# A fused layer on one core: another order of the first transfers, another form of the first norm's roots, a stage for the sigmoid, and a new merge of the stage lists

## What was changed

The loads of the head are issued in another order, and three rows of biases get a semaphore of their own, on which the first use of them waits. In the `stats` stage of the first norm, POOL raised eight values (two norms, four tiles) to the power -0.5 in one instruction; now it takes the four of the attention's norm first and signals, then the four of the other norm, in a power of its own. The sigmoid of beta leaves the `roots` stage for a stage `betas` at the head of the list `solve keys`, before `lengths`; the semaphore that released both now comes after the square root, and DVE waits for beta right where it reads it. `MERGE` is written anew (only its first line is shown here of each; later ones differ too: in the new one, for example, stages of the `state` chain of the first half, number 71, stand between the projections of the second half, 57 and 58).

```diff
--- before.py
+++ after.py
@@ -118,7 +118,7 @@
 
 
 def solve_keys(t):
-    return [("lengths", t), ("roots", t), ("keys", t)]
+    return [("betas", t), ("lengths", t), ("roots", t), ("keys", t)]
 
 
 def by_pool(a, i):
@@ -203,31 +203,32 @@
 
 
 MERGE = """
-    1 2 0*2 1*2 2 1 2 3 5 4 5 2 5*2 3 5*4 4 5*6 6 5 6 5 6*2 5 6*11 5*2 6 9 6*2 9 3 6 7 10 3 7 4 10 7*2 17 7*2 4
...
+    1 2 0*2 1*2 2*2 3 5 2 4 1 3 5*3 4 5*10 6 5 6 3 5 6*2 5 6*5 5 6*3 5 3 9 4 6*2 4 9 7 6*2 7 6 7*2 6 7*2 6 7*2
...
 """
 
 
@@ -347,7 +348,7 @@
         rstd = sb("rstd", [5 * NQ, 2, QT_])
         shifted = sb("shifted", [5 * NQ, QT_])
         more = sb("more", [NQ, QT_])
-        halves = sb("halves", [2 * QT_])
+        halves = sb("halves", [QT_])
         YN = sb("YN", [2, QT_, C])
         scratch_t = sb("scratch", [1024])
         scratch = scratch_t[:, :]
@@ -415,6 +416,7 @@
 
         x_in = [sem(f"x_in{q}") for q in range(NQ)]
         consts_in = sem("consts_in")
+        rows_in = sem("rows_in")
         w_in_in = sem("w_in_in")
         w2_in = sem("w2_in")
         w1_in = [sem(f"w1_in{i}") for i in range(W1_SLOTS)]
@@ -452,6 +454,7 @@
         added = sem("added")
         keys_ready = sem("keys_ready")
         length2_ready = sem("length2_ready")
+        betas_ready = sem("betas_ready")
         roots_ready = sem("roots_ready")
         kt_copied = sem("kt_copied")
         kt_ready = sem("kt_ready")
@@ -473,7 +476,8 @@
         dve_done = sem("dve_done")
         act_done = sem("act_done")
 
-        N_SMALL = 8
+        N_SMALL = 5
+        N_ROWS = 3
 
         def quad(t, q):
             return t[:, q * QT_:(q + 1) * QT_, :]
@@ -575,19 +579,22 @@
 
         @block.sync
         def _(sp):
-            for b in range(NB):
-                sp.dma_start(x_rows(0, b), x_dram(residual, 0, b)).then_inc(x_in[0], 16)
-            sp.dma_start(wfc, w_fc).then_inc(consts_in, 16)
-            sp.dma_start(wproj, w_proj).then_inc(consts_in, 16)
-            sp.dma_start(gain[:, :], ln_g.rearrange("(c o) -> c o", o=1)).then_inc(consts_in, 16)
-            sp.dma_start(shift[:, :], ln_b.rearrange("(c o) -> c o", o=1)).then_inc(consts_in, 16)
-            sp.dma_start(b1_rows[0:NE * FC, :], b1.rearrange("e (c p) -> (e c) p", p=P)).then_inc(consts_in, 16)
-            sp.dma_start(b2_rows[0:NE, :], b2).then_inc(consts_in, 16)
-            sp.dma_start(b2_rows[NE:NV, :], b2[0:NV - NE, :]).then_inc(consts_in, 16)
-            sp.dma_start(b_out[0:1, :], bo.rearrange("(o c) -> o c", o=1)).then_inc(consts_in, 16)
-            for q in range(1, NQ):
+            def fetch_x(q):
                 for b in range(NB):
                     sp.dma_start(x_rows(q, b), x_dram(residual, q, b)).then_inc(x_in[q], 16)
+
+            fetch_x(0)
+            sp.dma_start(wfc, w_fc).then_inc(consts_in, 16)
+            sp.dma_start(gain[:, :], ln_g.rearrange("(c o) -> c o", o=1)).then_inc(consts_in, 16)
+            fetch_x(1)
+            sp.dma_start(shift[:, :], ln_b.rearrange("(c o) -> c o", o=1)).then_inc(consts_in, 16)
+            sp.dma_start(wproj, w_proj).then_inc(consts_in, 16)
+            sp.dma_start(b1_rows[0:NE * FC, :], b1.rearrange("e (c p) -> (e c) p", p=P)).then_inc(consts_in, 16)
+            fetch_x(2)
+            fetch_x(3)
+            sp.dma_start(b2_rows[0:NE, :], b2).then_inc(rows_in, 16)
+            sp.dma_start(b2_rows[NE:NV, :], b2[0:NV - NE, :]).then_inc(rows_in, 16)
+            sp.dma_start(b_out[0:1, :], bo.rearrange("(o c) -> o c", o=1)).then_inc(rows_in, 16)
             for e in range(NE):
                 sp.dma_start(w2[:, e, :, :], W2[e].rearrange("(c p) d -> p c d", p=P)).then_inc(w2_in, 16)
             at = 0
@@ -668,16 +675,19 @@
                 if kind == "stats":
                     what, q = s[1:]
                     n = stats_no[s]
-                    rows = 2 if what == "Y" else 1
                     mean, var = mv[:, n, :, 0], mv[:, n, :, 1]
                     pool.wait_ge(var_ready, n + 1)
+
+                    def power(i, scale, shift):
+                        link(pool.tensor_scalar(var_eps[:, n % 2, i, :], var, scale, shift, ALU.mult, ALU.add))
+                        return pool.tensor_tensor(rstd[:, n, i, :], var_eps[:, n % 2, i, :], halves[:, :], ALU.pow)
+
                     if what == "Y":
 
-                        pool.tensor_scalar(var_eps[:, n % 2, 1, :], var, 1.0 + EPS, EPS * EPS, ALU.mult, ALU.add)
-                    link(pool.tensor_scalar(var_eps[:, n % 2, 0, :], var, EPS, 1.0, ALU.add, ALU.mult))
-                    pool.tensor_tensor(rstd[:, n, 0:rows, :].rearrange("p a i -> p (a i)"),
-                                       var_eps[:, n % 2, 0:rows, :].rearrange("p a i -> p (a i)"),
-                                       halves[:, 0:rows * QT_], ALU.pow).then_inc(rstd_ready, 1)
+                        power(1, 1.0 + EPS, EPS * EPS).then_inc(rstd_ready, 1)
+                        link(power(0, 1.0, EPS))
+                    else:
+                        power(0, 1.0, EPS).then_inc(rstd_ready, 1)
                     if what != "F":
                         link(pool.tensor_scalar(shifted[:, n, :], mean, -1.0, None, ALU.mult))
                         pool.wait_ge(rstd_ready, n + 1)
@@ -820,6 +830,8 @@
                       .then_inc(full(s), 1)
                 elif kind == "bias2":
                     f, n = s[1:]
+                    if f == n == 0:
+                        pe.wait_ge(rows_in, 16 * N_ROWS)
                     wait_used(pe, ("turn", "w", f, n))
                     wb = take(s)
                     for i in range(QT_):
@@ -1049,11 +1061,17 @@
                         last = act.activation(hidM[:, kk % 2, c, :], ZB[kk % 2][:, c * P:(c + 1) * P], ACT.Relu,
                                               bias=b1_cols[:, bass.ds(bias[k % LOADED], 1), c])
                     last.then_inc(z_used[kk % 2], 1)
+                elif kind == "betas":
+                    t = s[1]
+                    for i in range(BLK):
+                        wait_used(act, ("project", t, i))
+                    if t:
+                        act.wait_ge(keys_ready, t)
+                    act.activation(beta[:, :, :], qkvb[:, t, :, 3 * C:PW], ACT.Sigmoid).then_inc(betas_ready, 1)
                 elif kind == "roots":
                     t = s[1]
                     act.wait_ge(length2_ready, t + 1)
-                    act.activation(kn[:, 1, :, :], kn[:, 0, :, :], ACT.Sqrt)
-                    act.activation(beta[:, :, :], qkvb[:, t, :, 3 * C:PW], ACT.Sigmoid).then_inc(roots_ready, 1)
+                    act.activation(kn[:, 1, :, :], kn[:, 0, :, :], ACT.Sqrt).then_inc(roots_ready, 1)
                 elif kind == "keys":
                     t = s[1]
                     act.wait_ge(keys_ready, t + 1)
@@ -1331,6 +1349,7 @@
                         return a.rearrange("p j (h o) -> p j h o", o=1).to_broadcast([P, BLK, H, D])
 
                     link(dve.tensor_tensor(k4, k4, over_row(kn[:, 2, :, :]), ALU.mult))
+                    dve.wait_ge(betas_ready, t + 1)
                     link(dve.tensor_scalar(kn[:, 0, :, :], beta[:, :, :], -1.0, None, ALU.mult))
                     dve.tensor_tensor(nkb[:, t, :, :].rearrange("p j (h e) -> p j h e", h=H), k4,
                                       over_row(kn[:, 0, :, :]), ALU.mult).then_inc(keys_ready, 1)
```

More of the change, by code:

```diff
@@ new lines @@
+    10 7*2 10 7*2 17 7*2 17*2 8 7 17*2 8 7 33*2 17 8*2 33*2 7 8 21*3 8*3 17 8*5 7 8*2 7 25 11 8*2 25 11 29 37*2
+    29 37 33 37 33 41 37 41 37 33 37 41 37 33 37 41 37 33 37 41 37 33 8*2 37 12 37 33 37 41 37 41 33 37 12 37 33
+    41 37 41 37 45 18 37 33 37 33 37 41*2 37 45 37 33 41 37 33 37 41 37 45 37 33 41 37 33 37 41 18 45 37 18 33
+    37 41 18 37 18 33 37*2 33 37*2 41 33 45 41 37 18 37 22 41 45 22 37 41 37*2 41 37 45 37 41 37 34 18 41 45 22
+    34*3 49 26*2 30 38*2 30 38 34 38 34 38 42 38 42 34 38*2 42 34 38*2 42 49 34 38 49 55 38 34 38*2 56 34 55 42
@@ new lines @@
+    34 38 42 56 55 42 56 38 55 56 55 56*2 34 56*5 55*6 38 59*2 38*3 42 38 42 34 46 59 38 42 34 38 59 38*2 34 38
+    42 46 42 61 65 38 34 61 34 38*2 61 65 38 34 67 42 46 61 34 38*2 61 65 67 42 67 61 34 38*2 61 65 42 67 61 34
+    46 38*2 61 65 42 38 61 67 34 61 65 38 42 46 38 61 38 61 65 61 42 67 63 65 38 63 38 63 42 67 46 63 38 63 38
+    63 42 67 42 46 38 63*2 67 38 42*2 67 46 73*2 63 67 63 67 50 63 67 63 67 63 67 63 67 63 67 63 67*2 69 73 67
+    69 67 73 67 69 73 67 69 67 65 67 63*2 67 65 63 67*2 63 65 67 50*2 65 67 73 67*2 58 67*2 57 67*2 69 73 58 71
@@ new lines @@
+    57 58 71 73 57 71 58 73 71 58 57 73 71 58 57 71 73 57 71 58*2 73 71 57 71 58 57 73 71 57 58 73 71 58 57 71
+    73 71 57 73 60 71 60 71 73 71 60 71*3 60 71 73 71 66 71*2 68 62 73 71*3 62 73 71*3 66 71*2 68 62 73 71*4 62
+    73 71*3 66 71 62 68 73 71*2 62 71*2 64 66 71 62 68 64*2 71 62 71*2 64 71 66 62 71 68 62 71 64 66 71 62 68
+    62*2 66 71 64 71 68 62 73 66 71 64 68 74 68*2 64 74 68 64 68 64 68 64 68 64 68 64 68 64 68 64 68*2 64 71 74
```

(11 more changed lines are left out.)

## What the kernel has to compute

```python
def _layernorm(x, eps=1e-5):
    return (x - mean(x)) / sqrt(var(x) + eps)

x = x + attn_a(_layernorm(x))     # attn_a(r): r + out(square(relu(score(_layernorm(r) * g + b))))
x = x + ffn(_layernorm(x))        # 8 experts, 2 a token, W1, b1, relu, W2, b2
x = x + deltanet(_layernorm(x))
x = x + ffn(_layernorm(x))        # the same weights once more

def deltanet(x):                  # 16 heads of 8
    q, k, v = x @ Wq + bq, x @ Wk + bk, x @ Wv + bv
    k = k / (norm(k) + 1e-6)
    beta = sigmoid(x @ Wbeta + bbeta)
    # S += beta * (v - S k) k^T ; o = S q, token after token
    return o @ Wo + bo
```

## Baseline

| | |
|---|---|
| median of 3 runs (lowest, highest) | 588.63 us (587.68, 589.8) |
| the profiled execution, its own time | 590.16 us |
| span of its profile | 588.4 us |
| PE busy / PEld busy | 462.5 us (79%) / 379.2 us |
| DVE / ACT / POOL busy | 353.4 / 222.6 / 186.2 us |
| mean granted TensorE clock, as a share of full | 0.835 |
| chain of waits, by engine | PE 44%, DVE 26%, issue 14%, POOL 6%, ACT 5%, DMA 3% |

### One profiled run, no edit

How to read it: one execution, slowest core, us unless ns; L and a number is a source line. 1 busy time by engine, 2 the same in 40 slices (tenths; PEclk the granted TensorE clock), 3 DMA queues, 4 the chain that set the end, 5 groups by cost and what they waited for, 6 DMA issues and landing times.

```text
span 588.4 us, 13516 instructions
## 1 busy us (share of the span) xinstructions
PE 462.5 (79%) x4910; PEld 379.2 (64%) x4910; DVE 353.4 (60%) x736; ACT 222.6 (38%) x630; POOL 186.2 (32%) x202
## 2 busy tenths in 40 slices
PE   2676588998978789972599999786679899899960
PEld 1112145897957689931488889754458898899960
DVE  4798853363136979868998999859711336412110
ACT  1675345555655331333211123002335015466640
POOL 5633611123520225510434434242601401422004
PEclk9996669999989899976557699855558999989995
DMA  5400212364622220000000000000212013556512
GB/s 152 106 1 1 93 51 72 92 168 123 197 69 82 63 64 28 20 2 1 2 2 1 3 1 1 1 2 2 86 64 72 19 37 112 155 159 191 175 55 71
DMA packets 31638, 38.20 MB, mean 65 GB/s; under 512 B 4267, under 2 KB 17750, under 8 KB 31574
## 3 DMA queue, kind: packets, MB, share of 16 engines
q1 hardware_dynamic: 29526, 33.15, 19.6%
q0 software_dynamic: 2048, 4.20, 2.4%
HBM read 32.09 MB, written 5.24 MB: 63 GB/s over the span
## 4 chain that ended last, share of the span: by engine, by line
PE 44%; DVE 26%; issue 14%; POOL 6%; ACT 5%; DMA 3%; DVEq 1%; SPq 1%; POOLq 0%; ACTq 0%
PE CB L919 7%; PE ZB L849 7%; PE YB L863 7%; PE WB L894 5%; PE WB L940 4%; POOL acc L704 3%; ACT ST L1088 3%; PE ZB L797 3%; PE WB L746 2%; DVE scratch L1369 2%; DVE ring L1159 2%; PE WB L807 2%; DVE rr L1394 2%; PE WB L874 1%; POOL rstd L678 1%
## 5 line engine op out<-in xcount | busy, mean ns | idle before, releaser
L1049 ACT ACTIVATE hidM<-ZB,b_cols 128x128 f32<-128x128 f32 x368 | 104.9, 370 | 109.5 <-PE ZB L849 105.9
L1295 DVE SCALAR_TENSOR_TENSOR acc<-YB,wt,acc 128x128 f32 x92 | 32.2, 350 | 134.3 <-PE YB L863 94.8
L849 PE MATMUL ZB<-xT,w 128*128 x736 | 106.4, 292 | 5.2 <-issue 3.2
L863 PE MATMUL YB<-w,hidM 128*128 x736 | 100.9, 281 | 7.8 <-DVE acc L1295 5.3
L849 PEld LDWEIGHTS ZB<-xT,w 128*128 128x128 f32 x736 | 96.5, 205 | 10.2 <-issue 9.8
L863 PEld LDWEIGHTS YB<-w,hidM 128*128 128x128 f32 x736 | 91.4, 195 | 13.2 <-issue 12.6
L919 PE MATMUL CB<-ST,unfolded 32*32 32x8 f32 x2016 | 51.5, 203 | 38.2 <-ACT ST L1088 38.2
L894 PE MATMUL WB<-ident,ring 128*128 128x128 f32 x512 | 75.8, 307 | 6.3 <-POOL ring L713 6.3
L919 PEld LDWEIGHTS CB<-ST,unfolded 32*32 32x32 f32 x2016 | 39.9, 140 | 55.1 <-ACT ST L1088 46.4
L894 PEld LDWEIGHTS WB<-ident,ring 128*128 128x128 f32 x512 | 68.7, 215 | 8.2 <-POOL ring L713 7.5
L1088 ACT ACTIVATE ST<-CB 128x16 f32<-128x16 f32 x126 | 25.0, 198 | 109.0 <-PE CB L919 108.9
(11 more groups left out here) (167 smaller groups left out, 613.7 us busy)
## 6 DMA issues: line engine op xcount, KB each, us to landing
w<-in_L_ffn_W SPq DMA_DIRECT2D x100, 256.0 KB, 2.9
acc<-by_pos SPq DMA_DIRECT2D x8, 256.0 KB, 3.3
done_by_pos<-acc SPq DMA_DIRECT2D x32, 64.0 KB
X<-in_L_attn_a_residual SPq DMA_DIRECT2D x8, 128.0 KB, 2.8
out<-X SPq DMA_DIRECT2D x8, 128.0 KB, 2.4
by_pos<-FN,pos POOLq DMA_INDIRECT x32
acc<-done_by_pos,pos POOLq DMA_INDIRECT x32
unfolded<-in_L_attn_a_w_fc SPq DMA_DIRECT2D x1, 64.0 KB
```

What stands on the lines that cost most here:

```text
L849: last = pe.matmul(ZB[kk % 2][:, c * P:(c + 1) * P], w1[:, kk % W1_SLOTS, c * P:(c + 1) * P], tile, start=True, stop=True)
L863: last = pe.matmul(YB[kk % 2][:, 0:C], hidM[:, kk % 2, c, :], w2[:, bass.ds(experts[k % LOADED], 1), c, :], start=(c == 0), stop=(c == FC ...
L1049: last = act.activation(hidM[:, kk % 2, c, :], ZB[kk % 2][:, c * P:(c + 1) * P], ACT.Relu, bias=b1_cols[:, bass.ds(bias[k % LOADED], 1), c])
L1295: dve.scalar_tensor_tensor(out=sums, in0=YB[kk % 2][:, 0:C], scalar=weight, in1=sums, op0=ALU.mult, op1=ALU.add).then_inc(y_used, 1)
```

## A guess before measuring

The head was taken as bound by its first transfers and POOL. Gains of 1.4 us there, 1.2 and 0.4 us at the keys (together 3.0 us) and 0.3 us for the merge gave 585.3 us, range 579.5 to 590.0.

## On the chip

Change in run time: +1.6%.

The changed kernel took 598.69 us (median of 4 runs, 594.51 to 601.84) against 588.74 us before; the ratio is 1.0158, 95% interval 1.0121 to 1.0195. It is slower, by 1.6%. The profiled execution spans 594.3 us, before 588.4 us, so the two traces show 5.9 us of a difference whose median is 10 us.

The account below looks back on a forecast made before the run.

Parts of the forecast that it names:

- The first score: Head: six small loads go behind the second quarter's rows, which land about 2 us sooner; first score 1.5 us before 14.96 us.
- One load said to be issued when it was: Head: wproj, with wfc and b1, remains before the first score and is issued about when it was.
- the first squares: Head, POOL: after four quarters, with two powers each, it reaches them about 1.3 us sooner than at 21.77 us.
- The term for the head: Start of the kernel up to the attention: about 1.4 us of gain stays, as the attention behind is a steady pipeline.
- Taking the sigmoid out of the path to the keys: Keys: sigmoid with table load, 1.6 us, leaves the path between lengths and reciprocals; gains of 1.2 us and 0.4 us.
- The term of 0.4 us: Second half's keys: gain from moving the sigmoid, where DVE stands only 0.41 us at line 1323.
- that of 1.2 us: First half's keys: gain from moving the sigmoid, where DVE stands 0.44 us and also waited among feed-forward products.
- The sum without the merge: Head and keys together: 3.0 us gained.
- The merge was given: New order of stages on all engines: not priced, given 0.3 us more of gain and a spread of several us.
- The way to the slower side: Second half's projections: ACT waits in the sigmoid stage, DVE starves, some 4 us lost, ending at 591 us; slower 0.14.

## Afterwards

### Why the prediction was wrong

A gain of about 3 us was forecast, to 585.3 us (579.5 to 590.0); the kernel took 598.7 us and is 1.6% slower.

The main cause is the new merge, the sequence that fixes each engine's order. With all of the change but the merge the kernel took 587.3 us; the merge adds 11.4 us to that. With one stretch of the new merge put back in the old order on all engines, from the projections of the second half of the tokens to the last output of the first, the kernel took 590.4 us: 8.3 of the 11.4 us lie there. That much is shown by runs; how the stretch loses it is read from the traces, as follows. VectorE has three pieces of work there: the solves and final sums of the first half (its output coefficients, tiles `Z` and `rr`), the keys and substitution of the second half (tile `kt`), and the second half's products (tile `ring`), which TensorE sums. The old order makes most of the solves and the final sums behind the substitution and between the products. The new one makes the solves between the second half's projections and the final sums (17.6 us of VectorE) among its keys and first steps of the substitution, so the products come last. The substitution then ends at 336.5 us in place of 302.8 us, and from 280 to 340 us TensorE does 61 matmuls of the sums of products in place of 142 and works 33.9 us in place of 50.5 us, while VectorE is nearly full either way. The sums are done afterwards: from 340 to 375 us TensorE is busy 33.9 of 35 us and VectorE 24.2 us in place of 34.1 us. Work that overlapped now runs one engine after the other.

Two runs bear on that reading, and neither brought the time back by itself. With the first half's solves and final sums alone at their old place (there some of these sums read other coefficients) TensorE did 107 of those matmuls in that time, so their place does hold the products up; but the kernel took 608.6 us: VectorE stood 9.7 us for slots of `ring` that TensorE's new order frees late, and its last product came at 375.7 us in place of 364.3 us. With the old order on TensorE and ScalarE alone it took 612.6 us: only 60 such matmuls were done in that time, so the sums are late because the products are. VectorE's order is thus part of the cost, but the runs show the cost of the whole stretch's order and not that of VectorE's share. The projections together again gave 600.3 us and the first half's last state steps moved ahead 599.9 us, so neither the state steps between the projections nor the end of the state chain behind the sums is the cause by itself. The remaining 3.1 us, in the merge outside the stretch, were not located; in the traces the second pass of the feed-forward layer ends 4.0 us late with the new merge (251.4 against 247.4 us).

Point by point:

- The first score was forecast 1.5 us earlier: it came 1.85 us earlier (13.11 against 14.96 us), with the second quarter's rows at 6.62 in place of 9.03 us, and a power of four values took 1.05 us where 1.06 us had been read. One load said to be issued when it was, wproj, went out at 4.95 us in place of 2.70 us; the score did not wait for it, as TensorE stood for VectorE's norm last.
- POOL was to reach the first squares 1.3 us sooner, and 1.4 us were to stay: the squares came 0.83 us sooner, since a quarter costs POOL about 4.0 us in place of 3.5 us, as foreseen. But little stayed: with all but the merge the third step of the attention was 0.3 us ahead and its first quarter's sum came at 43.7 us against 43.9 us. The term for the head, the start of the kernel, was too large by about 1.1 us; the lead on VectorE and TensorE shrinks at the step that waits for POOL's squares.
- Taking the sigmoid out of the path to the keys was to give 1.2 us and 0.4 us: with all but the merge the keys came 0.6 us (first half) and 0.8 us (second half) sooner than before, 0.4 us each beyond the lead at the end of the projections. The term of 0.4 us holds; that of 1.2 us, which goes with the first half and its waits among products of the feed-forward layer, is a third of what was said, as those waits stayed. The table load that went with the sigmoid took 1.28 us, as did that of the square root. The Trainium skill, ScalarE activation tables: per-element evaluation and per-set limits, section What a function is on this engine, gives a table load as 1283 ns; the traces agree with 1.28 us for both.
- The sum without the merge was 3.0 us; 2.3 us were measured (ratio 0.9961, 0.994 to 0.9983). So the total of these terms came near by luck in part: the traces, one execution each, show most of the gain between 247 us, where the one without the merge is 0.6 us ahead, and 390 us, where it is 2.6 us ahead, and not in the head.
- The merge was given 0.3 us more of gain and a spread of several us, without a row to price it: this is the step that failed. A rewritten order of all stages was treated as noise about zero, where it was the largest term by far and 11.4 us to the worse.
- The way to the slower side was named in the right stretch, with 4 us lost where state steps stand between the projections and VectorE starves. They do hold it up (the projections end at 279.7 in place of 267.1 us, of which 4.0 us stood before; VectorE is busy 13.4 of 23 us there in place of 18.7, the granted clock 0.50 in place of 0.72), yet putting the projections together brought no time back (600.3 us). By the traces it is the work of VectorE put ahead of the second half's substitution and products that costs, together with an order of TensorE made for it.

### What to carry to other kernels

When a change reorders stages on in-order engines, ask of the fullest engine which of its results another engine is waiting to consume, and look whether the new order makes those first: an engine that is nearly full either way (VectorE here 55.0 of 60 us before, 57.9 after) starves its consumer when it first makes what feeds nobody yet, and the consumer's work comes back as a serial tail. Orders of engines that share buffers belong together: put back for some of the engines alone, an old order that was good was worse here than either whole order (608.6 and 612.6 us against 588.7 and 598.7 us). And measure the safe edits of a change without its rewritten schedule: here they were worth 2.3 us that the schedule hid.

### What the runs showed of the hardware

The clock went with the schedule. From 255.8 to 348.0 us the kernel after had the granted clock of TensorE at 0.50 without a break, the lower of its two levels, while TensorE waited 21.0 us for the state chain on ScalarE from 280 to 340 us; before, its mean from 280 to 340 us was 0.61. An eight-matmul sum of products took 2.07 us there and 1.09 us later, at the full clock. How much of the 11.4 us is due to this was not separated. An estimate from these rows: the part of the chain of waits from 338.8 to 348.0 us, matmuls at the low level, would have taken about 4 us less at the full one; but before, too, such sums stood in the chain at the low level (five of 2.0 us each from 297 to 311 us).

A small power on POOL grows with its values: 1.68 us for eight values a partition and mostly 1.0 to 1.1 us for four (one of the head's eight took 1.58 us). Two of four values so cost more than one of eight.
